# A fused adaLN block: slots to experts' inputs in two halves, and the engines' lists re-planned

## What was changed

The step from attention outputs to experts' inputs (product, transposition, moments, root, normalisation, scaling) is written twice, for samples 0 to 7 and 8 to 15, and the first half stands within the drain of the first stage. The lists of all four engines are in another order, the PSUM banks are shared in another way, with other waits for it, and the four dummy products ahead of the experts are gone. GpSimd keeps the residual by a tensor_tensor in place of a tensor_scalar, the late weights are loaded after the taps of sample 3 in place of those of sample 14, and there are two dummies in place of one at one place of the last stage.

```diff
-        hn_ps = bank(7, T)
+        hn_ps = bank(5, T)
         gate_ps = bank(3, IC, T)
-        conv_ps = bank(4, IC, T)
-        hT_ps = bank(2, TT, I)
-        y_ps = bank(4, TT, D)
+        conv_ps = bank(0, IC, T)
+        hT_ps = bank(0, TT, I)
+        y_ps = bank(6, TT, D)
...
-        v_ps = bank(5, TT, D)
-        pT_ps = bank(0, TT, HS)
-        av_ps = bank(7, HG, S)
+        v_ps = bank(3, TT, D)
+        pT_ps = bank(5, TT, HS)
+        av_ps = bank(6, HG, S)
...
-                if b == 14:
+                if b == 3:
                     sp.dma_start(lw[:, :], late_w).then_inc(late_in, 16)
...
-                nc.gpsimd.tensor_scalar(xres[:, b, :], x1[:, :], gate_bias[:, 1, b:b + 1], None,
+                nc.gpsimd.tensor_tensor(xres[:, b, :], x1[:, :], gate_bias[:, 1, b:b + 1].broadcast_to([P, T]),
                                         ALU.add).then_inc(ev["x1_kept"], 1)
...
+            act.wait_ge(ev["x1_kept"], NS)
             hidden_silu(0)
...
             def gate(b):
                 wait(pe, ev["gsilu_ok"], b)
+                wait(pe, ev["v_ok"], b - 5)
...
             def conv(b):
                 pe.wait_ge(taps_in[b % 2], P // CG * 16 * (b // 2 + 1))
-                wait(pe, ev["ys_ok"], b)
+                wait(pe, ev["sth_ok"], b)
...
             def values(b):
-                wait(pe, ev["h2_ok"], b + 3)
+                wait(pe, ev["gsilu_ok"], b + 6)
+                wait(pe, ev["v_ok"], b)
...
+            def slots_product_first():
+                pe.wait_ge(ev["h2_ok"], 14)
+                mm(o_ps_of[0], part("d_wo"), att_t[:, slice(0, NS // 2), :]).then_inc(ev["o_first_mm"], 1)
...
+            def slots_product_second():
                 pe.wait_ge(ev["at_ok"], 16)
-                mm(o_ps, part("d_wo"), att_t[:, :, :]).then_inc(ev["o_mm"], 1)
...
+                mm(o_ps_of[1], part("d_wo"), att_t[:, slice(NS // 2, NS), :]).then_inc(ev["o_second_mm"], 1)
...
             def slot(t):
+                if exists(t + 2):
+                    in_product(t + 2)
...
-            for t in range(1, 12):
+            for t in range(4, 13):
                 slot(t)
...
             attend(15)
-            query(4)
-            slots_product()
-            query(5)
-            slots_to_rows()
-            query(6)
+            norms_to_features_first()
             query(11)
+            slots_product_second()
+            query(9)
+            slots_to_rows_second()
             query(8)
-            query(10)
-            query(9)
             query(15)
-            norms_to_features()
             query(14)
+            query(13)
             query(12)
-            query(13)
-            keep_warm(4)
+            norms_to_features_second()
             def hidden(g):
...
-            keep_warm(1, 0)
+            keep_warm(2, 0)
             scores2(2)
```

More of the change, by code:

```diff
@@ L390, in residual_bias @@
                 wait(pool, ev["x1_ok"], b)
+                if first(b):
+                    pool.wait_ge(ev["biases_ok"], 1)
                 if b in XRES_LOADS:
@@ L438, in lead @@
                 row_root(5)
-                residual_bias(0)
+                inner_root(1)
+                row_root2(0)
                 keep_residual(0)
                 residual_bias(1)
[L442 to L445, removed]
+                keep_residual(1)
                 inner_root(2)
                 row_root2(1)
-                row_root(7)
[L449 to L453, removed]
+                row_root(6)
+                residual_bias(2)
+                residual_bias(3)
+                inner_root(3)
+                row_root2(2)
+                keep_residual(2)
+                row_root(7)
                 residual_bias(4)
+                inner_root(4)
+                row_root2(3)
                 row_root(8)
+                keep_residual(3)
+                residual_bias(5)
+                inner_root(5)
+                row_root2(4)
+                row_root(9)
+                keep_residual(4)
+                residual_bias(6)
+                inner_root(6)
+                row_root2(5)
+                row_root(10)
+                keep_residual(5)
+                inner_root(7)
+                row_root2(6)
+                row_root(11)
+                residual_bias(7)
             pool.wait_ge(pool_ready, 1)
             lead()
-            for t in range(4, 15):
+            for t in range(7, 16):
                 slot(t)
[L461 to L464, removed]
+            slot_root_first()
+            slot_root_second()
             keep_residual(15)
-            slot_root()
             def keys_values(b):
@@ L524, in inner_rows @@
             def inner_rows(b):
+                wait(act, ev["rsh_ok"], b + 1)
                 wait(act, ev["y_mm"], b + 1)
-                wait(act, ev["rsh_ok"], b + 1)
                 for i in range(TT):
@@ L549, in value_copy @@
                 wait(act, ev["v_mm"], b + 1)
+                wait(act, ev["av_mm"], b)
                 nc.scalar.copy(val[:, :, :], v_ps).then_inc(ev["v_ok"], 1)
@@ L627, in lead @@
[L627 to L642, removed]
@@ L659, in lead @@
-                projected(9)
             lead()
-            for t in range(7, 18):
+            for t in range(2, 11):
                 slot(t)
+            exponentials(8)
+            gate_tanh(12)
+            prob_copy(7)
+            projected(13)
+            modulated_rows2(9)
+            value_copy(7)
+            inner_rows(11)
+            gate_tanh(13)
+            modulated_rows(14)
+            mlp_in(11)
+            exponentials(9)
+            prob_copy(8)
+            modulated_rows2(10)
@@ new lines, in _ @@
+            projected(14)
+            value_copy(8)
+            inner_rows(12)
+            gate_tanh(14)
+            modulated_rows(15)
+            mlp_in(12)
+            exponentials(10)
+            modulated_rows2(11)
+            projected(15)
+            inner_rows(13)
+            prob_copy(9)
+            value_copy(9)
+            query_copy(1)
+            mlp_in(13)
+            gate_tanh(15)
+            exponentials(11)
+            modulated_rows2(12)
+            prob_copy(10)
@@ new lines, in _ @@
+            inner_rows(14)
+            value_copy(10)
+            mlp_in(14)
+            modulated_rows2(13)
+            exponentials(12)
+            prob_copy(11)
+            inner_rows(15)
+            value_copy(11)
+            mlp_in(15)
+            query_copy(5)
+            exponentials(13)
+            modulated_rows2(14)
+            value_copy(12)
+            prob_copy(12)
+            query_copy(2)
+            prob_copy(13)
+            value_copy(13)
+            exponentials(14)
@@ L799, in inner_product @@
             def inner_product(b):
+                wait(pe, ev["h_ok"], b + 1)
+                wait(pe, ev["attm_ok"], b - 4)
                 for i in range(TT):
@@ L805, in attend @@
             def attend(b):
-                wait(pe, ev["hn_ok"], b + 8)
-                wait(pe, ev["v_ok"], b + 1)
                 wait(pe, ev["attm_ok"], b)
+                wait(pe, ev["pT_ok"], b + 1)
+                if b == 11:
+                    pe.wait_ge(q_ok_of[1], 2)
+                if b == 9:
+                    pe.wait_ge(q_ok_of[1], 1)
                 for i in range(TT):
@@ L846, in inner_to_features @@
                 wait(pe, ev["ys_ok"], b + 1)
-                wait(pe, ev["v_ok"], b - 3)
-                if first(b):
-                    pe.wait_ge(ev["biases_ok"], 1)
+                if b == 15:
+                    pe.wait_ge(ev["o_first_ok"], 1)
                 for i in range(TT):
@@ L854, in scores @@
             def scores(b):
-                wait(pe, ev["sth_ok"], b + 3)
                 wait(pe, ev["h2_ok"], b + 1)
+                wait(pe, ev["exp_ok"], b)
                 for c in range(HC):
@@ L867, in project_out @@
             def project_out(b):
+                wait(pe, ev["x1_ok"], b)
+                if first(b):
+                    pe.wait_ge(ev["out_m_ok"], 1)
                 for c in range(IC):
@@ L883, in prob_to_tokens @@
             def prob_to_tokens(b):
+                wait(pe, ev["hn_ok"], b + 7)
+                wait(pe, ev["prob_ok"], b + 1)
                 wait(pe, ev["pT_ok"], b)
-                wait(pe, ev["prob_ok"], b + 1)
                 for i in range(TT):
@@ L965, in slot @@
                     inner_product(t)
+                if exists(t - 4):
+                    values(t - 4)
                 if exists(t - 1):
                     residual_to_tokens(t - 1)
+                if exists(t - 2):
+                    scores(t - 2)
+                if exists(t + 2):
+                    gate(t + 2)
                 if exists(t + 3):
                     norm_to_features(t + 3)
-                if exists(t - 2):
-                    scores(t - 2)
-                if exists(t - 4):
-                    values(t - 4)
                 if exists(t):
```

(316 more changed lines are left out.)

330 lines of the change are left out of this document (154 added, 176 removed).

## The program it belongs to

```python
h = _layernorm(x, axis=-1) * (1 + ca) + sa
x = x + ga * _L0_attn_ref(h, ...)      # in_proj, conv over 4 tokens, * silu(gate), norm, MLP, out
h = _layernorm(x, axis=-1) * (1 + cb) + sb
x = x + gb * _L0_ffn_ref(h, ...)

# in _L0_ffn_ref:
q = jnp.broadcast_to(slot_query, (Bx, NS, D))
o = q + _mha(q, x, x, d_Wq, d_bq, d_Wk, d_bk, d_Wv, d_bv, d_Wo, d_bo)     # tokens to slots
h = _layernorm(os, e_ln_g[None, :, None, :], e_ln_b[None, :, None, :])
u = jax.nn.silu(jnp.einsum('besd,edf->besf', h, e_W1) + e_b1[None, :, None, :])
g = jax.nn.silu(jnp.einsum('besd,edf->besf', h, e_Wg) + e_bg[None, :, None, :])
y = jnp.einsum('besf,efd->besd', u * g, e_W2) + e_b2[None, :, None, :]
o = o + y.reshape(Bx, NS, D)
out = _mha(x, o, o, c_Wq, c_bq, c_Wk, c_bk, c_Wv, c_bv, c_Wo, c_bo)       # slots to tokens
```

## Baseline

| | |
|---|---|
| median of three runs | 231.01 us |
| profiled execution, its own time | 231.82 us |
| span of its trace | 230.0 us |
| TensorE busy | 216.5 us (94%) |
| VectorE busy | 177.9 us (77%) |
| ScalarE busy | 129.9 us (56%) |
| GpSimd busy | 95.9 us (42%) |
| granted TensorE clock | 0.997 of full speed |

### Profiler output for the unedited kernel

One profiled execution on the slowest core, in us unless ns is written; L12 is line 12 of the kernel. 1 busy time (PEld: TensorE's weight loads), 2 busy tenths in 40 slices (PEclk: granted clock), 3 DMA queues, 4 the chain that ended last, 5 costly groups with the idle time before them and its releaser, 6 DMA issues.

```text
span 230.0 us, 5500 instructions
## 1 busy us (share of the span) xinstructions
PE 216.5 (94%) x1910; PEld 171.5 (75%) x1910; DVE 177.9 (77%) x634; ACT 129.9 (56%) x328; POOL 95.9 (42%) x172
## 2 busy tenths in 40 slices
PE   8999989999999999999989998999999779999984
PEld 8887667787898898898879686766736657877762
DVE  2775878987988988987876788754484399999981
ACT  2246166457548457547646464678666345676661
POOL 3313636553743653553351455200100346567640
PEclk9999999999999999999999999999999999999998
DMA  6699989847955756955950999200000001111112
GB/s 217 212 330 370 362 309 321 310 182 255 326 210 198 261 213 219 353 195 197 358 186 29 284 226 343 111 0 4 1 0 3 3 0 45 49 47 60 58 46 68
DMA packets 16155, 40.03 MB, mean 174 GB/s; under 512 B 1792, under 2 KB 3968, under 8 KB 14592
## 3 DMA queue, kind: packets, MB, share of 16 engines
q1 hardware_dynamic: 16128, 39.69, 50.0%
HBM read 20.71 MB, written 2.10 MB: 99 GB/s over the span
## 4 chain that ended last, share of the span: by engine, by line
PE 55%; DVE 19%; POOL 9%; DMA 5%; ACT 5%; issue 4%; SPq 1%; ACTq 0%; POOLq 0%; DVEq 0%
PE ps L770 44%; PE ps L773 12%; DVE work L1676 4%; DVE prob L1630 4%; DVE work L1662 3%; DMA x_in<-x_tok 3%; DMA sw<-setup_w 2%; POOL xres L408 2%; POOL rsh L387 2%; POOL xres L394 2%; DVE xres L1686 2%; DVE work L1681 1%; ACT work L528 1%; DVE work L1353 1%; SPq L339 1%
## 5 line engine op out<-in xcount | busy, mean ns | idle before, releaser
L770 PE MATMUL ps<-work,sw 128*128 128x256 f32 x192 | 48.9, 387 | 0.4 <-DVE work L1273 0.4
L773 PE MATMUL ps<-sw,work 128*128 128x128 f32 x258 | 42.2, 276 | 3.0 <-ACT val L550 1.4
L773 PEld LDWEIGHTS ps<-sw,work 128*128 128x128 f32 x258 | 31.4, 141 | 13.2 <-ACT work L528 4.1
L770 PEld LDWEIGHTS ps<-work,sw 128*128 128x128 f32 x192 | 34.0, 190 | 6.5 <-issue 2.1
L528 ACT ACTIVATE work<-ps,rsh 128x128 f32<-128x128 f32 x32 | 10.0, 364 | 31.5 <-POOL rsh L387 31.3
L394 POOL TENSOR_TENSOR xres<-xres,gate_bias 128x256 f32<-128x256 f32 x16 | 10.0, 622 | 42.2 <-DVE work L1353 42.2
L387 POOL TENSOR_TENSOR rs<-ve,half_neg 128x2 f32<-128x2 f32 x33 | 23.4, 708 | 2.6
L479 POOL TENSOR_TENSOR work<-work 128x512 f32<-128x512 f32 x16 | 16.9, 1059 | 14.5 <-DVE work L1681 14.4
L770 PE MATMUL ps<-w,sw 128*32 128x256 f32 (+1 forms) x384 | 21.5, 348 | 0.8 <-ACT work L528 0.7
L385 POOL TENSOR_TENSOR ve<-mv,eps 128x2 f32<-128x2 f32 x33 | 6.6, 199 | 35.5 <-DVE mv L1259 28.4
L770 PE MATMUL ps<-prob_t,work 128*128 128x256 f32 x64 | 17.7, 400 | 2.1 <-ACT prob_t L716 0.9
(11 more groups left out here) (135 smaller groups left out, 480.1 us busy)
## 6 DMA issues: line engine op xcount, KB each, us to landing
w<-p SPq DMA_DIRECT2D x64, 257.5 KB, 2.7
w<-e_w SPq DMA_DIRECT2D x6, 1024.0 KB, 6.6
wg<-e_wg SPq DMA_DIRECT2D x4, 1024.0 KB, 5.1
out<-xres SPq DMA_DIRECT2D x16, 128.0 KB, 1.7
w<-e_w SPq DMA_DIRECT2D x1, 1280.0 KB, 8.5
xres<-x_feat SPq DMA_DIRECT2D x2, 512.0 KB, 5.8
xres<-x_feat SPq DMA_DIRECT2D x1, 1024.0 KB, 7.9
x_in<-e_b SPq DMA_DIRECT2D x4, 256.0 KB, 5.2
```

The source lines that it names most:

```text
L770: return nc.tensor.matmul(dst, lhs, rhs, start=first, stop=last)
L773: return nc.tensor.transpose(dst, src, ident)
```

## Timing with the edit

Change in run time: -1.1%.

The changed kernel took 228.92 us (median of four, 227.78 to 230.17) beside 231.47 us for the kernel before on the same chip: ratio 0.9888, 95% interval 0.9845 to 0.9931. Timed again on another chip, six times, it took 228.45 us beside 232.13 us, ratio 0.9839 (0.9805 to 0.9874). The ratios leave out a few slow executions that the medians of the kernel before hold, so a ratio can differ a little from the quotient of two medians. The trace after is that of the slowest of the four executions, 230.17 us.

A forecast was written before the change was run, and what follows sets the result against it. TensorE was taken to bound the first stage, with gaps only at its ends. Join 1, drain gaps 1, first samples 0.7 and residual 0.3 us off, a dummy 0.3 us on: 231.0 - 2.7 = 228.3 us, 8 in 10 between 225.2 and 231.6.

The forecast's parts named there:

- faster by over 1%: Outcome given chance 0.53, beside 0.36 for within 1% and 0.11 for slower by over 1%.
- the removal of the four dummy products: Ahead of the experts: they could begin at 164.75 us, after ScalarE's last query copy, so removal alone gives only 0.35 us.
- the half chain: Second half's slots at the first stage's end: estimated at 5 us, with about 4.3 us of products left to cover it.
- the join: First stage's end to the experts: half the slots done earlier leave a chain half as wide; 1 us off.
- TensorE's gaps in the drain: Idle 1.21 us between 140 and 150 us, 0.34 us between 155 and 160; five queries move there; 1 us off.
- The first samples: First stage's start, where TensorE is idle for 1.25 us between 20 and 30 us: 0.7 us off.
- The shorter kept residual on GpSimd: GpSimd's step that keeps the residual gets shorter: 0.3 us off.
- The added dummy in the last stage: One more dummy ahead of the last stage: adds 0.3 us.
- The way to be slower: PSUM bank sharing puts 0.5 us into each of nine looped samples: 232.8 or 233.5 us; slower by over 1% 0.11.

## Review

### Why the prediction was right

The forecast was 228.3 us, 225.2 to 231.6 us, with faster by over 1% as the likeliest case; measured were 228.92 us beside 231.47 us before and, on another chip, 228.45 us beside 232.13 us. The sum came out, but not by all of its terms.

**The main cause of the gain** is the end of the first stage. From the scores of sample 9 to the first expert product (the two marks) it took 56.22 us before and 53.30 us after, 2.92 us less. About 0.2 us of it is only a shift of the first mark, since the new order has done a values product more by then and a pair of transpositions less. From the first expert product to the end it was 64.90 us before and 64.93 to 64.97 us after. Two parts add up, and each was measured. With the new lists but the slots of all samples in one piece the stretch between the marks took 54.95 us (230.27 us in all, ratio 0.9927): the new lists save 1.27 us. The halves save the other 1.65 us (1.82 us by the medians): the chain behind the last attention product is 4.87 us in place of 6.50 us, 1.63 us shorter, and TensorE's waits for it fall from 0.52 + 1.20 to 0.84 us.

**The halves need the new lists.** With the chain cut to samples 8 to 15 in the old lists, and no dummies, the kernel stayed at 0.9992 of before (0.9963 to 1.0022). There, ScalarE still had twelve query copies to make behind its table load; the last ended at 164.55 us, while the experts' inputs were ready at 163.49 us. The new lists put eight of the sixteen copies ahead of the table load in place of four, so that the others end at 162.99 us and the slots' chain is what ends last. Only then does a shorter chain pay. The new lists do not need the halves: alone they gave the 1.27 us above.

**The dummies.** The prediction put the removal of the four dummy products at 0.35 us, the distance from the last query copy to the first expert product. With the dummies alone taken out the kernel took 232.01 us beside 232.13 us, and the experts began 56.22 us after the scores of sample 9, as before. The step that failed is that TensorE would start as soon as the last copy's row ends: it started 0.36 us after it (164.95 to 165.31 us). The reading that the 1.05 us of dummies were not on the path was right.

**The join and the gaps of the drain.** The prediction estimated the half chain at 5 us and took 1 us off for the join, without working it out, and 1 us off for TensorE's gaps in the drain. The chain measured 4.87 us. The halves gave 1.65 us and the new lists 1.27 us, some 1.05 us without the shift of the mark: 2.7 us in place of 2 us. The mechanism was right, and the term of the join was too small. The gaps did fill. From the scores of sample 9 to the end of the last attention product TensorE was idle for 3.08 of 48.61 us before and for 1.01 of 48.35 us after, in which it now also does four more queries of 0.43 us each. The prediction had five queries move ahead; nine in place of five stand ahead of the last attention product.

**The first samples.** The prediction took 0.7 us off for them, because it read 1.25 us of idle time between 20 and 30 us as a gap that a better order closes. The gap was mostly two waits, 0.48 us for VectorE and 0.68 us for ScalarE, and the new lists did close it: in none of four traces with the new lists does TensorE wait for either engine between 20 and 60 us. What the prediction left out is the DMA of the taps, the shifted copies of the rows that the convolutions of samples 0 and 1 read. No wait for it shows in the old lists; in the new ones it is 1.93 and 0 us in the two profiles of the change, 1.30 us with the slots in one piece and 1.66 us with the lead filled by four more dummies, which kept the clock at 1.00 and took 228.41 us in place of 228.45 us. The first three also ran over 3 us of the lead at 0.50 of the clock, the 1.2 GHz level. So the scores of sample 9 began at 110.12, 108.37, 109.22 and 108.05 us, beside 108.88 to 109.09 us in the old lists.

Whether 0.7 us came is not shown. By the medians on the second chip the change gained 3.68 us, 0.8 us more than between the marks; among executions with a mean clock of 0.997 or more it is 231.7 to 228.5 us, which leaves 0.3 us; and on the first chip the gain was 2.55 us in all, which leaves nothing. Why the taps come late for the new order was not tried.

**The small terms.** The shorter kept residual on GpSimd (0.93 to 0.61 us each), put at 0.3 us, was not tried alone, and it is a rival for a part of the 1.27 us of the new lists. In the trace of before, the chain of work that ended last runs through GpSimd three times between 106 and 156 us, and each time through the kept residual (line 408), for 0.91 us, ahead of the root that ScalarE and then TensorE wait for. One of the three, by start, us, engine, tile and line:

```profile
139.73 0.61 POOL xres L394
140.35 0.91 POOL xres L408
141.26 0.17 POOL veh L385
...
141.50 0.87 POOL rsh L387
...
142.45 0.62 ACT work L528 x2
...
143.48 0.85 PE ps L773 x6
```

In the four traces with the new lists that chain has no step of GpSimd there. Whether the shorter step or its other place did it stays open. The added dummy in the last stage was put at 0.3 us; the stretch from the experts on grew by 0.03 to 0.07 us. The late weights' earlier load was not tried alone either.

**The way to be slower** was a wait of 0.5 us per sample in the loop from the new sharing of PSUM banks. It did not come: TensorE is shown busy for 30.00 of 30.00 us from 60 to 90 and from 90 to 120 us, and a sample takes 8.36 us in place of 8.40 us.

The Trainium skill, in "Perfetto Trace Analysis", section "Identifying the Most-Contended Engine", says that the busy share of matmuls is no good measure of how near TensorE is to its limit. This case's traces agree in that the share tells nothing of the gain: it was 94% before and 94% after. What showed where time could be had was the pace of the samples and the wait that ended last ahead of the experts.

### What to carry to other kernels

Ahead of a stage, find every chain that must end before it starts, and how late each ends. Here there were two, the slots' inputs (164.04 us) and the query copies (164.75 us). Shortening the first alone gave nothing that could be measured; moving the second ahead, along with the rest of the new lists, gave 1.05 to 1.27 us, and shortening the first after that another 1.65 us. Dummy work can fill a wait for another engine: four dummies of 1.05 us did so here, and taking them out gained nothing that could be measured. A gap that closes can uncover a wait behind it: early waits for VectorE and ScalarE went away here, and in three of four traces a wait of 1.3 to 1.9 us for a DMA took their place.

### What was not expected of the hardware

The first expert product started 0.36 us after the last query copy's row on ScalarE ended (164.95 to 165.31 us, and 164.55 to 164.91 us in another run), but 0.09 to 0.10 us after VectorE's last row when that came last (163.34 to 163.43 us, 164.07 to 164.17 us). It is not ScalarE as such: in the trace of before, TensorE started the last attention product 0.05 us after the copy of ScalarE that it waited for (157.01 to 157.06 us). What makes the difference was not tried.

In the first trace after, TensorE fell to 0.50 of its clock, the 1.2 GHz level, from 9 to 12 us, after it had been idle for 0.90 us in a wait, over at 7.58 us, for a setup load. In the old lists without the dummies a wait of 1.60 us for the same load was followed by a clock of 1.00 from 8 to 13 us. What brought the fall is open. The Trainium skill, in "TensorE: Matmul & The Clock Gate", section "HAM oscillation — how this bites in real kernels", tells of a kernel whose waits for a DMA were each followed by the lower clock. Those waits were longer than both of these, so neither trace tests it.

ScalarE's change of table function took 1.56 us here: the row of the load is 1.28 us, and from the end of the last copy ahead of it (157.74 us) to the start of the next copy (159.30 us) it is 1.56 us in the trace of before, with a dummy activation of 0.20 us in it. The Trainium skill, in "ScalarE: Activation LUTs", section "What ACT_TABLE_LOAD costs", has about 1.28 us for the load, which agrees, and about 1.38 us of drain beside it, which this trace does not show.
